# Where VectorE turns the adjacency matrix of the odd iterations in a fused conv, message-passing and GIN kernel

## The chip, the cores and the metric

One core of a Trainium2 chip runs the whole kernel. The metric is the device time of one execution in microseconds (us); the lower, the better.

## What is computed

The input is x of 32 graphs with 256 nodes of 128 features, and adj, a 0/1 matrix of 256 x 256 for each graph. Two layers follow each other, each with a residual sum and a layernorm. Cut to what matters:

```python
# layer 0, on x
h      = relu(bn1(conv1x1(x)));  x_conv = relu(bn2(conv17(h)) + x)
s      = x @ w_se.T + b_se;      A = exp(-|s_n - s_m|^2) * adj
x_nmp  = A @ relu(x @ w_msg.T + b_msg)
r, z   = sigmoid(gi_r + gh_r), sigmoid(gi_z + gh_z)     # gi of [x_conv, x_nmp], gh of x
x      = layernorm(x + (1 - z) * tanh(gi_n + r * gh_n) + z * x)
# layer 1
h      = (1 + eps) * x + adj @ x
x      = layernorm(x + relu(h @ W1 + b1) @ W2 + b2)
```

adj enters twice: as the mask on A in layer 0, and in the sum over neighbours in layer 1. Both want it with the neighbour on the partitions, that is, turned.

## The kernel before

The 32 graphs are worked in 16 pairs, one pair in each iteration i = 0 to 15 (PAIRS = 16); the last iteration is written out as a tail. Layer 0 of pair i and layer 1 of pair i-1 share iteration i. The 17-tap convolution works on quads (two pairs, q = i // 2) by seven evaluation points, so even and odd iterations do different parts of it: `point_minus`, `point_plus` and `point_infinite` are its products on TensorE, `conv_pair` and `conv_sum` the sums over them on VectorE, `v_other`, `v_unit_first`, `v_unit_last`, `v_differences` and `v_infinite` the evaluation of the next quad's input on VectorE, and `v_first`/`v_second` the split of it in two parts by ScalarE and VectorE.

There is no planner. Each engine has its own program, an order written out by hand, and semaphores between them; an engine does its instructions strictly in that order and waits where a semaphore isn't there yet. What matters around the change:

- **VectorE, head of an iteration** (L1196 to L1215): `state_out(i-1)` (L1085, L1087: yT), layernorm statistics of both layers (L1094, L1100, `join_halves`), then, in odd iterations and in iteration 0, `turn_adj(i)`, then `split_x` of the pair three ahead (L942), `conv_pair` (L1010, L1011; in odd iterations the pair of point 0 of the next quad, which waits for `plus_done` of TensorE), and `mask(i)` (L1067), which multiplies exp of the distances in PSUM by adjT.
- **VectorE, rest of an even iteration** (L1216 to L1238): `v_infinite`, `conv_sum(q, 1)`, `v_second(q, 3)`, `v_unit_first(q+1)`, `conv_pair(q, 2)`, `xn_second`, `agg_second`, `conv_sum(q, 2)`, `conv_out_infinite(q)` (L1031, the infinite point's addition), `conv_second(i)` (L1036, which writes xc_lo and waits for xc_hi, which ScalarE makes at L727 from the result of L1031), `v_differences`, `v_unit_last`, and then `new_gate(i)` (L1077), which waits for ScalarE's r_t (L740).
- **VectorE, end of an odd iteration** (L1251): `turn_adj(i+1)` for the even iteration that follows. Iteration 14 also does its `turn_adj(15)` there.
- `turn_adj(i)` (L1052) is one instruction, a transpose of 32 x 32 blocks of adj_sq into adjT (L1059). It waits for the DMA of adj_sq and, from i = 2, for `agg_done` of i-1, since adjT is two buffers used in turn. SyncE loads the matrix of i+2 (L446) once `adj_turned` says that the buffer is free.
- **TensorE, odd iteration** (L1663 on): `turn_lr`, `point_minus`, `turn_y(i)` (L1576, waits for yT), `distances(i)` (L1523), `point_plus` (ends in L1355), `x_gates`, `first_conv` (ends in L1473; not in iteration 13), `neighbours(i)` (L1559 on amask, which waits for `mask(i)`), `aggregate` (L1559 on adjT, waits for x1 of ScalarE's L769), `x_reset_gate`, `point_minus(ahead, 1)` (waits for ScalarE's ghn, L735, and v_lo), `gin_hidden`, `nmp_gates`, `conv_gates` (waits for xc_lo), `messages`, `gin_out`.
- **GpSimd**: `scale_shift` (L555, L557, L559) turns the layernorm terms into scale and shift, on which ScalarE's `ln1_apply` (L769) waits.

Of the kernel before, what the change touches and what calls it, by code (L numbers as in the profile page):

```python
# [13 lines left out]
def build_program(nc, x, adj, w_se, b_se, conv1_w, bn1_g, bn1_b, bn1_m, bn1_v, conv2_w, bn2_g, bn2_b, bn2_m,  # L14
# [15 lines left out]
    PAIRS = B // BP  # L30
# [63 lines left out]
    with ExitStack() as ctx:  # L94
# [278 lines left out]
        def head(i):  # L373
            return i + AHEAD if i + AHEAD < PAIRS else None
# [4 lines left out]
        def ln_slots(i):  # L379
            return BOTH_SLOTS if i >= 2 else LN1_SLOTS  # L380
# [547 lines left out]
        def _(dve):  # L928
# [22 lines left out]
            def padded(tile, at, n=2):  # L951
                return tile[:, at:at + 4 * VN].rearrange("c (j s) -> c j s", s=4)[:, :, 0:n]

            def v_pair(q, a, step):
                dve.wait_ge(v_step, step)
                if q >= 1:

                    dve.wait_ge(v_split, 4 * (q - 1) + a + 1)
                dve.scalar_tensor_tensor(v_t[:, plus(a), :], ev[:, :, 0], ALPHAS[a], ev[:, :, 1],
                                         ALU.mult, ALU.add)  # L960
                dve.scalar_tensor_tensor(v_t[:, minus(a), :], ev[:, :, 0], -ALPHAS[a], ev[:, :, 1],  # L961
                                         ALU.mult, ALU.add).then_inc(v_ready, 1)
# [14 lines left out]
            def v_other(q, a):  # L977
                dve.wait_ge(v_step, STEPS * q + 3)
                dve.scalar_tensor_tensor(ev[:], padded(g1, 0), -0.25 if a == 1 else -4.0, padded(g1, 2),
                                         ALU.mult, ALU.add).then_inc(v_step, 1)  # L980
                v_pair(q, a, STEPS * q + 3 + a)
# [45 lines left out]
            def conv_out_infinite(q):  # L1027
                dve.wait_ge(inf_done, q + 1)
                dve.wait_ge(y_added, 3 * q + 3)
                at = yc[q % 2][:].rearrange("c k (b s j e) -> c (k b) s j e", b=BP, s=2, e=2)[:, :, 1, :, 1]  # L1030
                dve.scalar_tensor_tensor(at, ps[:, POINT_BANK[INF], 0:HALF].rearrange("c (b j) -> c b j", b=4),  # L1031
                                         bn_scale[:, 1:2], at, ALU.mult, ALU.add).then_inc(conv_added, 1)

            def conv_second(i):
                dve.wait_ge(xc_hi_ready, i + 1)
                dve.scalar_tensor_tensor(xc_lo[:], yc[(i // 2) % 2][:, i % 2, :], 0.0, xc_hi[:].bitcast(F32),  # L1036
                                         ALU.max, ALU.subtract).then_inc(xc_ready, 1)
# [14 lines left out]
            def turn_adj(i):  # L1052
                dve.wait_ge(adj_loaded[i % 2], 16 * (P // SQ) * (i // 2 + 1))
                if i < 2:

                    dve.wait_ge(u_ready, 3)
                else:
                    dve.wait_ge(agg_done, i - 1)
                dve.transpose(adjT[i % 2][:].rearrange("c t (g n) -> c t g n", n=SQ),  # L1059
                              adj_sq[i % 2][:].rearrange("n (g c t) -> n t g c", c=SQ, t=2)).then_inc(adj_turned, 1)  # L1060
# [21 lines left out]
            def state_out(i):  # L1082
                dve.wait_ge(z_tanh, i + 1)
                dve.wait_ge(d_ready, i + 1)
                dve.scalar_tensor_tensor(d[:], z_t[:], 1.0, d[:], ALU.add, ALU.mult).then_inc(e_ready, 1)  # L1085
                dve.wait_ge(e_ready, i + 1)
                dve.scalar_tensor_tensor(yT[:], xT[i % T_RING][:], 4.0, d[:], ALU.mult, ALU.subtract)\  # L1087
                    .then_inc(y_ready, 1)

            def ln1_tiles(n):  # L1090
                bank = y_bank(n, WHOLE)
                dve.wait_ge(y_turned, n)
                for t in range(TILES):
                    ins = dve.bn_stats(st[:, t, :], ps[:, bank, t * P:(t + 1) * P])  # L1094
                return ins

            def ln2_tiles(n):
                dve.wait_ge(y2_ready, n)
                for t in range(TILES):
                    ins = dve.bn_stats(st[:, TILES + t, :], y2[:, t, :])  # L1100
                return ins

            def join_halves(n, slots, ins):
                ins.then_inc(ln_stats, 1)
                dve.wait_ge(ln_stats, n)
                dve.tensor_tensor(half[:, slots], st[:, slots, 1], st[:, slots, 4], ALU.subtract)
                dve.tensor_tensor(var[:, slots], st[:, slots, 2], st[:, slots, 5], ALU.add).then_inc(ln_sums, 1)
                dve.tensor_tensor(mean[:, slots], st[:, slots, 1], st[:, slots, 4], ALU.add)
                dve.wait_ge(ln_sums, n)
                dve.tensor_tensor(sq[:, slots], half[:, slots], half[:, slots], ALU.mult)  # L1110
                dve.scalar_tensor_tensor(var[:, slots], var[:, slots], 1.0 / D, ln_eps[:, slots],
                                         ALU.mult, ALU.add).then_inc(ln_terms, 1)
                dve.wait_ge(ln_terms, n)
                dve.scalar_tensor_tensor(var[:, slots], sq[:, slots], 0.25, var[:, slots], ALU.mult, ALU.add)\
                    .then_inc(ln_var, 1)

            def agg_second(n):
                dve.wait_ge(h_hi_ready, n)
                dve.tensor_tensor(h_lo[:], ps[:, A1, :], h_hi[:].bitcast(F32), ALU.subtract).then_inc(h_ready, 1)
# [73 lines left out]
            for i in range(PAIRS - 1):  # L1193
                q, even = i // 2, i % 2 == 0
                ahead = q + 1 if not even and q + 1 < QUADS else None
                if i >= 1:  # L1196
                    state_out(i - 1)
                if i >= 2:
                    ins = ln2_tiles(i - 1)
                if i >= 1:  # L1200
                    ins = ln1_tiles(i)
                    join_halves(i, ln_slots(i), ins)
                if i == 0:
                    split_wave(6)
                    conv_pair(0, 1)
                    split_wave(7)
                if i == 0 or not even:
                    turn_adj(i)
                if head(i) is not None:
                    split_x(head(i))  # L1210
                if even and i >= 1:
                    conv_pair(q, 1)
                elif ahead is not None:
                    conv_pair(ahead, 0)
                mask(i)  # L1215
                if even:  # L1216
                    v_infinite(q)
                    conv_sum(q, 1)
                    if i == 0:
                        split_wave(8)  # L1220
                        split_wave(9)
                    v_second(q, 3)
                    if i >= 1 and q + 1 < QUADS:
                        v_unit_first(q + 1)
                    conv_pair(q, 2)
                    xn_second(i)
                    if i == 0:
                        split_wave(10)
                    if i >= 1:
                        agg_second(i)  # L1230
                    conv_sum(q, 2)
                    conv_out_infinite(q)
                    conv_second(i)
                    if i == 0:
                        v_unit_first(1)
                    if q + 1 < QUADS:
                        v_differences(q + 1)
                        v_unit_last(q + 1)  # L1238
                else:
                    if ahead is not None:  # L1240
                        v_other(ahead, 1)
                        v_second(ahead, 1)
                    xn_second(i)
                    agg_second(i)
                    if ahead is not None:
                        conv_sum(ahead, 0)
                    conv_second(i)
                    if ahead is not None:
                        v_other(ahead, 2)

                if not even or i == PAIRS - 2:  # L1251
                    turn_adj(i + 1)
                new_gate(i)
                if even and q + 1 < QUADS:
                    v_second(q + 1, 0)
                if message(i) is not None and message(i) < SEEDED:
                    message_out(message(i))
                if ahead is not None:
                    v_second(ahead, 2)
                if i + 1 < PAIRS and head(i + 1) is not None:  # L1260
                    turn_x(head(i + 1))
                if i >= 1:
                    ln2_residual(i)
# [527 lines left out]
```

## Time and profile before

| | |
|---|---|
| median of 3 runs | 409.94 us (409.62 to 411.55) |
| the profiled execution, its own time | 409.67 us |
| its span, first to last instruction | 407.9 us |
| mean granted TensorE clock | 0.996 of full speed |
| busy: TensorE 385.2 us, VectorE 335.1 us, ScalarE 260.2 us, GpSimd 161.7 us | 94%, 82%, 64%, 40% of the span |

All times in the rows below are microseconds from the start of the span. A row of the timeline gives the start, the duration, the engine (PE is TensorE's matmuls, PEld its weight loads, DVE is VectorE, ACT ScalarE, POOL GpSimd, SPq SyncE's DMA issues), the line in the kernel, the operation with what it writes and reads, and, in brackets, how long the engine was idle ahead of it and what ended that. "issue" there means that the profile found no releaser.

### The profile page before, as it was taken

The numbers are of one execution on the slowest core, as the hardware profiler recorded it, in microseconds if no ns is written. First come the engines' busy times: TensorE is split into PE (matmuls) and PEld (weight loads), VectorE is DVE, ScalarE is ACT, GpSimd is POOL, SyncE is SP. The second block draws the span as 40 slices with busy tenths as digits, with TensorE's granted clock in tenths as the row PEclk, the third lists the DMA queues.
The fourth block names the chain that finished last, engine by engine and source line by source line (L and its number), as shares of the span: only waits on it lengthen the run. The fifth ranks groups of instructions, "written<-read, shape, count | busy, mean of one in ns | idle before, by whom it ended". The sixth has DMA issues, their size and how long they took to land.

```text
span 407.9 us, 6912 instructions
## 1 busy us (share of the span) xinstructions
PE 385.2 (94%) x2302; PEld 336.6 (83%) x2302; DVE 335.1 (82%) x728; ACT 260.2 (64%) x525; POOL 161.7 (40%) x323
## 2 busy tenths in 40 slices
PE   6999987999999999999999999999999999999984
PEld 6889866888889888888889888888889888888753
DVE  6799888798979788798969888798978878785796
ACT  3566465758675777757675777757676676647253
POOL 5142033381615524281614524281624615280624
PEclk9999999999999999999999999999999999999998
DMA  7922112120304012130313012300122002000001
GB/s 224 220 35 49 31 27 53 18 60 27 74 31 80 26 29 51 39 65 27 63 44 77 26 28 53 78 2 26 24 55 53 1 28 53 27 0 27 1 26 53
DMA packets 66441, 19.47 MB, mean 48 GB/s; under 512 B 59699, under 2 KB 66246, under 8 KB 66278
## 3 DMA queue, kind: packets, MB, share of 16 engines
q1 hardware_dynamic: 66110, 17.77, 18.7%
q10 hardware_dynamic: 168, 1.12, 0.8%
q0 software_dynamic: 128, 0.13, 0.3%
q8 instruction: 19, 0.31, 0.3%
q14 instruction: 16, 0.13, 0.1%
HBM read 14.82 MB, written 4.19 MB: 47 GB/s over the span
## 4 chain that ended last, share of the span: by engine, by line
PE 82%; DVE 9%; issue 4%; ACT 2%; DMA 1%; POOL 1%; POOLq 0%; DVEq 0%
PE ps L1353 15%; PE ps L1355 14%; PE ps L1354 14%; PE ps L1559 14%; PE ps L1613 7%; PE ps L1489 3%; PE ps L1576 2%; PE ps L1523 2%; PE ps L1602 2%; PE ps L1600 2%; PE ps L1601 2%; DMA late<-in_L_gnn_conv_w_dram 1%; DVE yT L1087 1%; DVE d L1085 1%; PE ps L1471 1%
## 5 line engine op out<-in xcount | busy, mean ns | idle before, releaser
L1353 PE MATMUL ps<-v_hi,w_hi 128*128 128x256 f32 x272 | 81.9, 301 | 1.9 <-DVE v_lo L995 1.9
L1354 PE MATMUL ps<-v_lo,w_hi 128*128 128x256 f32 x272 | 77.5, 285 | 0.0
L1355 PE MATMUL ps<-v_hi,w_lo 128*128 128x256 f32 x272 | 77.5, 285 | 0.0
L594 POOL TENSOR_TENSOR d<-xT,n_t 128x512 f32<-128x512 f32 x15 | 19.1, 1272 | 109.7 <-ACT n_t L746 109.7
L1353 PEld LDWEIGHTS ps<-v_hi,w_hi 128*128 128x128 f32 x272 | 51.3, 189 | 4.8 <-DVE v_lo L995 2.1
L1354 PEld LDWEIGHTS ps<-v_lo,w_hi 128*128 128x128 f32 x272 | 51.4, 189 | 0.8
L1355 PEld LDWEIGHTS ps<-v_hi,w_lo 128*128 128x128 f32 x272 | 51.4, 189 | 0.0
L564 POOL TENSOR_TENSOR late<-x,b_row 128x512 f32<-128x512 f32 x14 | 18.1, 1290 | 56.0 <-DVE v_t L961 51.4
L1559 PE MATMUL ps<-amask,msg 128*128 128x256 f32 x128 | 31.3, 387 | 5.8 <-issue 4.2
L1023 DVE SCALAR_TENSOR_TENSOR yc<-m_pm,ls,yc 128x512 f32<-128x512 f32 x48 | 33.8, 747 | 0.0
L1559 PEld LDWEIGHTS ps<-amask,msg 128*128 128x128 f32 x128 | 23.0, 189 | 12.6 <-issue 10.1
L1613 PE MATMUL ps<-gin,hidden 128*128 128x128 f32 x256 | 31.5, 276 | 0.7 <-ACT hidden L787 0.4
L570 POOL TENSOR_TENSOR adjT<-adjT,diag 128x512 f32<-128x512 f32 x16 | 20.3, 1269 | 28.0 <-DVE yT L1087 27.8
L1559 PE MATMUL ps<-adjT,x 128*128 128x256 f32 x128 | 30.3, 380 | 0.9 <-DVE x L1286 0.9
L1613 PEld LDWEIGHTS ps<-gin,hidden 128*128 128x128 f32 x256 | 30.0, 192 | 1.4 <-ACT hidden L923 0.7
L769 ACT ACTIVATE x<-ps,shift,rstd 128x128 f32<-128x128 f32 x56 | 21.1, 457 | 15.4 <-POOL shift L559 15.4
L995 DVE TENSOR_TENSOR v_lo<-v_t,v_hi 128x552 fp32r<-128x552 f32 (+1 forms) x32 | 21.3, 667 | 11.0 <-ACT v_hi L714 10.9
L1559 PEld LDWEIGHTS ps<-adjT,x 128*128 128x128 f32 x128 | 24.2, 190 | 4.4 <-DVE x L1286 1.0
L557 POOL TENSOR_TENSOR rstd<-var,minus_half 128x8 f32<-128x8 f32 (+1 forms) x16 | 26.9, 1684 | 0.0
L714 ACT ACTIVATE v_hi<-v_t 128x552 fp32r<-128x552 f32 (+1 forms) x32 | 19.6, 613 | 9.4 <-DVE v_t L961 9.4
L795 ACT ACTIVATE late<-late,shift,rstd 128x128 f32<-128x128 f32 x60 | 24.6, 485 | 1.1 <-POOL shift L559 1.1
L703 ACT ACTIVATE ps<-ps 128x1024 f32<-128x1024 f32 x16 | 16.1, 1008 | 13.8 <-PE ps L1523 13.8
(208 smaller groups left out, 1052.9 us busy)
## 6 DMA issues: line engine op xcount, KB each, us to landing
adj_sq<-in_adj_dram SPq DMA_DIRECT2D x64, 128.0 KB, 2.8
out_dram<-late SPq DMA_DIRECT2D x15, 256.0 KB, 2.1
x_in<-in_x_dram SPq DMA_DIRECT2D x48, 64.0 KB, 2.4
late<-in_L_gnn_conv_w_dram ACTq DMA_DIRECT2D x1, 1088.0 KB, 5.4
x_in<-in_x_dram SPq DMA_DIRECT2D x4, 256.0 KB, 6.2
ih_nat<-in_L_gnn_w_ih_dram SPq DMA_DIRECT2D x1, 384.0 KB, 4.2
gin<-in_L_gnn_W_dram SPq DMA_DIRECT2D x2, 128.0 KB, 3.5
out_dram<-late SPq DMA_DIRECT2D x2, 128.0 KB, 1.7
```

The lines of the kernel that those rows point to most:

```text
L557: pool.tensor_tensor(rstd[:, slots], var[:, slots], minus_half[:, slots], ALU.pow).then_inc(ln_rstd, 1)
L570: pool.tensor_tensor(at, at, diag[:].unsqueeze(1).unsqueeze(1).to_broadcast([P, 2, BP, P]), ALU.add)\
L714: act.activation(v_hi[:, vs, :], v_t[:, vs, :], ACT.Copy).then_inc(v_hi_ready, 1)
L769: ins = act.activation(x1[:, t, :], ps[:, bank, t * P:(t + 1) * P], ACT.Identity, bias=shift[:, t:t + 1], scale=rstd[:, t:t + 1])
L795: ins = act.activation(out_tile(i)[:, t, :], y2[:, t, :], ACT.Identity, bias=shift[:, TILES + t:TILES + t + 1], scale=rstd[:, TILES + t:TI ...
L995: dve.tensor_tensor(v_lo[:, vs, :], v_t[:, vs, :], v_hi[:, vs, :].bitcast(F32), ALU.subtract)\
L1023: ins = dve.scalar_tensor_tensor(sums(q, p1), pm, ls[:, p1, a:a + 1], sums(q, p1), ALU.mult, ALU.add)
L1353: pe.matmul(dst, w_hi[:, block_, :], moving_hi, start=start, stop=False)
L1354: pe.matmul(dst, w_hi[:, block_, :], moving_lo, start=False, stop=False)
L1355: return pe.matmul(dst, w_lo[:, block_, :], moving_hi, start=False, stop=stop)
L1559: ins = pe.matmul(ps[:, bank, k * N:(k + 1) * N].rearrange("c (p n) -> c p n", p=2), stationary[:, 2 * k + t, :], columns, start=(t == 0), ...
L1613: ins = pe.matmul(ps[:, bank, t * P:(t + 1) * P], hidden[:, h, t * P:(t + 1) * P], gin2[:, h, :], start=(h == 0), stop=(h == 1))
```

## The change

The transposes of iterations 0 and 1 stay at the head of their own iteration, and those of the even iterations stay at the end of the odd iteration ahead of them. Those of iterations 3, 5, 7, 9, 11 and 13 go from the head of their own iteration to the even iteration ahead, between `conv_out_infinite(q)` and `conv_second(i)`. That of iteration 15 goes from the end of iteration 14 to the same place in iteration 14. No instruction is added or removed, and the order of the transposes among themselves is the same.

```diff
-                if i == 0 or not even:
+                if i < 2:
                     turn_adj(i)
                 if head(i) is not None:
                     split_x(head(i))
...
                     conv_sum(q, 2)
                     conv_out_infinite(q)
+                    if i >= 2:
+
+                        turn_adj(i + 1)
                     conv_second(i)
...
-                if not even or i == PAIRS - 2:
+                if not even:
+
                     turn_adj(i + 1)
                 new_gate(i)
```

## Rows read from the trace of the kernel before

**Rows 1.** The page, part 1: busy time, share of the span, instructions.
```profile
PE 385.2 (94%) x2302; PEld 336.6 (83%) x2302; DVE 335.1 (82%) x728; ACT 260.2 (64%) x525; POOL 161.7 (40%) x323
```

**Rows 2.** Chain of work that ended last, in order of time: start, us, what.
```profile
110.00 0.55 issue
...
294.90 0.55 issue
...
340.45 0.69 issue
```

**Rows 3.** Timeline of VectorE, head of iteration 3.
```profile
106.85 1.24 DVE L1059 STREAM_TRANSPOSE adjT<-adj_sq 128x1024 f32<-128x1024 f32 x1
108.01 0.65 DVE L942 TENSOR_TENSOR x_lo<-xT,x_hi 128x512 fp32r<-128x512 f32 x1
108.58 0.41 DVE L1010 SCALAR_TENSOR_TENSOR m_pm<-m_minus,ps 128x256 f32<-128x256 f32 x1
...
109.25 1.21 DVE L1067 TENSOR_TENSOR amask<-ps,adjT 128x1024 f32<-128x1024 f32 x1
```

**Rows 4.** Timeline of TensorE's matmuls, iteration 3.
```profile
104.24 0.28 PE L1355 MATMUL ps<-v_hi,w_lo 128*128 128x256 f32 x1
...
107.64 0.29 PE L1355 MATMUL ps<-v_hi,w_lo 128*128 128x256 f32 x1
...
109.38 0.39 PE L1472 MATMUL ps<-x_lo,conv_hi 128*128 128x512 f32 x1
109.61 0.40 PE L1473 MATMUL ps<-x_hi,conv_lo 128*128 128x512 f32 x1
```

**Rows 5.** Timeline of ScalarE, iteration 3.
```profile
104.56 0.38 ACT L720 ACTIVATE m_minus<-ps 128x256 f32<-128x256 f32 x1 [0.29 <-PE ps L1355]
...
105.93 1.01 ACT L703 ACTIVATE ps<-ps 128x1024 f32<-128x1024 f32 x1 [0.47 <-PE ps L1523]
...
108.97 1.50 ACT L769 ACTIVATE x<-ps,shift,rstd 128x128 f32<-128x128 f32 x4 [1.50 <-POOL shift L559]
...
112.02 0.66 ACT L714 ACTIVATE v_hi<-v_t 128x552 fp32r<-128x552 f32 x1 [0.61 <-DVE v_t L961]
...
113.07 0.68 ACT L735 ACTIVATE ghn<-ps,cols 128x512 f32<-128x512 f32 x1
```

**Rows 6.** Timeline of VectorE, iteration 13.
```profile
339.15 0.42 DVE L1010 SCALAR_TENSOR_TENSOR m_pm<-m_minus,ps 128x256 f32<-128x256 f32 x1
```

**Rows 7.** Timeline of TensorE's matmuls, iteration 13.
```profile
338.77 0.29 PE L1355 MATMUL ps<-v_hi,w_lo 128*128 128x256 f32 x1
```

**Rows 8.** Timeline of VectorE, end of iteration 4.
```profile
141.06 0.48 DVE L1031 SCALAR_TENSOR_TENSOR yc<-ps,bn_scale,yc 128x256 f32<-128x256 f32 x1
142.24 0.69 DVE L1036 SCALAR_TENSOR_TENSOR xc_lo<-yc,xc_hi 128x512 fp32r<-128x512 f32 x1 [0.70 <-ACT xc_hi L727]
...
145.38 0.69 DVE L1077 SCALAR_TENSOR_TENSOR u<-r_t,ghn 128x512 f32<-128x512 f32 x1 [0.50 <-ACT r_t L740]
```

**Rows 9.** Timeline of TensorE's weight loads: iteration 4, the first of conv_gates.
```profile
143.53 0.19 PEld L1353 LDWEIGHTS ps<-xc_hi,w_hi 128*128 128x128 f32 x1
```

**Rows 10.** Timeline of TensorE's weight loads, iteration 3: neighbours and point_minus(ahead, 1).
```profile
110.53 1.59 PEld L1559 LDWEIGHTS ps<-amask,msg 128*128 128x128 f32 x8 [0.95 <-issue]
...
114.55 0.19 PEld L1353 LDWEIGHTS ps<-v_hi,w_hi 128*128 128x128 f32 x1
```

**Rows 11.** Timeline of GpSimd, iterations 3, 4 and 14: scale_shift.
```profile
107.01 1.65 POOL L557 TENSOR_TENSOR rstd<-var,minus_half 128x8 f32<-128x8 f32 x1
108.73 0.21 POOL L559 TENSOR_TENSOR shift<-neg_mean,rstd 128x8 f32<-128x8 f32 x1
...
129.59 2.06 POOL L557 TENSOR_TENSOR rstd<-var,minus_half 128x8 f32<-128x8 f32 x1
...
361.91 0.66 POOL L559 TENSOR_TENSOR shift<-neg_mean,rstd 128x8 f32<-128x8 f32 x1
```

**Rows 12.** Timeline of SyncE's queue, iteration 3.
```profile
108.11 2.61 SPq L451 DMA_DIRECT2D adj_sq<-in_adj_dram  x4
```

## The prediction
> **What bounds the kernel now.** I read the page first: TensorE is busy 94% of the span, VectorE 82% [rows 1], so a gap in TensorE's row costs time and VectorE's work counts only where TensorE waits for it. Then the chain of work that ended last. It is TensorE nearly throughout, and the same pattern comes back with every pair of iterations; one of its few gaps is "issue" of 0.55 us ahead of L1559, once in each odd iteration from 3 to 11 (five times, of which the first and the last are shown), and 0.69 us in iteration 13 [rows 2]. "Issue" hides a releaser here, so I went to the timelines of iteration 3. TensorE's last matmul ahead of `neighbours` starts at 109.61, its 512-column matmuls stand 0.23 us apart (109.38 to 109.61), so the next could start at 109.84 [rows 4]. VectorE's `mask` runs 109.25 to 110.46 [rows 3], and the weight load of `neighbours` starts at 110.53 [rows 10], 0.07 us after it. So TensorE waits for the mask and loses about 0.72 us. Ahead of the mask stands VectorE's own queue without a gap: the transpose at 106.85, split_x, conv_pair, mask [rows 3]. exp, the mask's other input, is ready at 105.93 + 1.01 = 106.94 [rows 5], early. The transpose that is moved thus lies on the path in the odd iterations.
>
> **What leaves the odd iterations.** The transpose takes 1.24 us and the next instruction starts 1.16 us after it (106.85 to 108.01) [rows 3]. The mask doesn't gain all of that, since conv_pair between them needs the end of point_plus, which is TensorE's: its last matmul there starts at 107.64 and lasts 0.29, so it ends at 107.93 [rows 4]. What a reader of TensorE's result sees is told by ScalarE's copy, which starts at 104.56 after a matmul that ends at 104.24 + 0.28 = 104.52 [rows 4, 5]: 0.04 us. So conv_pair starts at 107.97 instead of 108.58 [rows 3], 0.61 us earlier (split_x, from 106.85 on, is done by 107.5). This is what is late next. The mask follows at its old distance and ends at 109.85, `neighbours` starts 0.61 us earlier too, and its first matmul 0.11 us behind the 109.84 at which TensorE is free. Five iterations (3, 5, 7, 9, 11) at 0.61 give 3.05 us.
>
> Iteration 13 has no split_x and no first_conv, and there conv_pair already starts at 339.15 [rows 6], while point_plus ends at 338.77 + 0.29 = 339.06 [rows 7]; with 0.04 that is 339.10. The gain is 0.05 us, however large its gap of 0.69. Iterations 1 and 15 gain nothing: 1 keeps its transpose where it was, and 15's was at no mask's head before.
>
> Bounds for the gain of one of the five: below, 0 (something else would hold the mask); above, 0.72, if the signal of point_plus came early enough for TensorE not to wait at all. I take 0.61, worked out from the nearest row.
>
> Does the 0.61 last to the end of the iteration? Behind `neighbours`, TensorE next meets x1 (L769), ready at 108.97 + 1.50 = 110.47; `aggregate` comes after the 1.59 us of weight loads of `neighbours`, so at 110.53 - 0.61 + 1.59 = 111.51 [rows 5, 10]: 1.04 us to spare. Then `point_minus(ahead, 1)` wants ghn, ready at 113.07 + 0.68 = 113.75 [rows 5], at 114.55 - 0.61 = 113.94 [rows 10]: 0.19, less 0.07 for the signal, leaves 0.12 even if ScalarE gained nothing. It does gain, since its v_hi waited 0.61 us for VectorE's v_t [rows 5], which comes earlier with the mask. I cost this at nothing. From there on all waits hang on TensorE's own results and move with it.
>
> **What arrives in the even iterations.** In iteration 4, L1031 runs 141.06 to 141.54, and xc_lo starts at 142.24 after 0.70 us of waiting for ScalarE's xc_hi [rows 8]. The transpose starts at about 141.46 (VectorE overlaps two neighbours by 0.08 us: 106.85 + 1.24 = 108.09 against 108.01 [rows 3]) and lets xc_lo start at 142.62, which is 0.38 us later than now. It ends at 143.31; the first weight load of conv_gates stands at 143.53 without a wait [rows 9]. That leaves 0.22 us, or 0.15 with 0.07 for the signal. Cost: nothing, and each further 0.1 us of delay past those 0.15 costs 0.1 us in each of seven iterations (2 to 14). Behind xc_lo, v_differences and v_unit_last are 0.38 us later; then VectorE waits 0.50 us for r_t ahead of L1077 [rows 8], so 0.12 of that wait is left and new_gate starts when it did. ScalarE's split of v_unit_last's result comes after that same r_t in its order, and VectorE's result is there by 145.3, just as r_t ends. In iteration 14 those two steps are absent.
>
> **The waits that move.** turn_adj's wait for agg_done stands behind agg_second, which needs the same sum, so it is met. Its wait for the load of the matrix is met too: the load for iteration 5 is issued at 108.11 now and its issues take 2.61 us [rows 12], and the moved transpose is at 141.46. Queued behind those waits are xc_lo and the first steps of the next quad. Freeing adj_sq earlier lets SyncE issue the four DMAs of the next matrix some us earlier, behind its loads of x and ahead of a store that waits for ScalarE anyway; nobody waits for either. Cost: nothing.
>
> **Sum.** 3.05 + 0.05 = 3.10 us. The profiled execution took 409.67 us; its span is 407.9, and the 1.8 around it don't change. It would take 406.6. It stands 0.27 below the median of the runs, 409.94, which would become 406.8.
>
> **Rival 1: GpSimd's layernorm chain takes the mask's place.** With the transpose gone, split_x starts at 106.85, right where the power of scale_shift starts (107.01). In iteration 3 that power runs under the transpose and takes 1.65 us; in iteration 4, where split_x runs at its start, 2.06 [rows 11]. So I expect 0.41 us more here, and shift, x1, and what follows on ScalarE later by as much. VectorE's v_t was 0.61 us behind in that chain and 0.12 was spare at ghn [rows 5, 10], so it costs only from 0.73 us on. A small instruction behind it can be stretched as well, shift takes 0.66 us in iteration 14 and 0.21 in iteration 3 [rows 11], 0.45 more: together 0.86, 0.13 over the point, in five iterations 0.7 us. That gives 407.5, and if the delay were 1.0 us, 408.2. Against it: at its new time, near 109.1, shift would meet the mask (108.6 to 109.85), which has one input in PSUM; in iteration 3 shift was as short as 0.21 beside conv_pair, which reads PSUM too [rows 3, 11]. The Trainium skill has the rule behind this (SBUF — State Buffer, Who interferes with whom): a VectorE instruction with two inputs in SBUF contends with a GpSimd instruction that reads SBUF, and the second to come waits for the whole of the first. By that rule split_x, of 0.65 to 0.71 us, can hold the power up by no more than its own length, which would leave the sum as it is; the trace shows 0.41.
>
> **Rival 2: the mask isn't what holds `neighbours`.** Then nothing is gained, 409.9. For it stands only the word "issue". Against it, the distance of 0.07 us from the mask's end to the weight load, which I found in all six of these iterations.
>
> **Rival 3, slower: xc_lo comes too late.** The place is the even iterations' conv_gates, the point 0.15 us beyond the 0.38 that I expect. If nothing of the transpose went into the 0.70 us of waiting, xc_lo would start 1.16 later than now, at 143.40, end at 144.09, and TensorE would load at 144.16 instead of 143.53 [rows 8, 9]: 0.63 us in seven iterations, 4.4, less the 3.1 gained: 411.2. For it: the margin of 0.15 is thin. Against it: VectorE has nothing else to wait for at 141.46, xc_hi is made by ScalarE meanwhile, and the transpose waits for nothing of ScalarE's.
>
> **How the numbers follow.** Chances: my forecast 0.79, rival 1 0.09, rival 2 0.07, rival 3 0.05. What a measurement of this kernel can tell from no change is about 0.5%, 2.05 us: faster means below 407.9. My forecast and most of rival 1 lie below: 0.85. Rival 2 and the rest of rival 1: 0.10. Rival 3: 0.05. The range: the upper bound of the gain, 5 x 0.72 + 0.05 = 3.65, gives 406.3, and 0.3 for the spread of the runs makes 406.0; above it takes in rival 1 to 408.2. It leaves out rivals 2 and 3.
>
> **What would show it.** In the changed profile the gap ahead of L1559 in iterations 3 to 11 is gone but for 0.1 us or less, and some 0.6 us is left in 13; L1010 in odd iterations starts right behind a matmul's end, with a short wait of VectorE for TensorE ahead of it; xc_lo in even iterations has no wait for ScalarE left and conv_gates no wait for xc_lo; the power takes 2.06 in odd iterations as well; an odd iteration from 3 to 11 is 0.61 us shorter and an even one as long as before. Wrong would be: a wait of TensorE ahead of conv_gates or point_minus(ahead, 1), or a gap of 0.5 that stays.

## The result, and the profile after

| | before | after |
|---|---|---|
| median | 411.27 us (20 executions, 409.56 to 413.08) | 408.62 us (20 executions, 406.83 to 410.75) |
| ratio | | 0.9933, 95% interval 0.9917 to 0.9949 |
| the profiled execution, its own time and span | 409.67, 407.9 us | 408.55, 406.7 us |

The change makes the kernel 0.67% faster, which is clear of noise. One thing is needed to read every number below: the executions of both kernels lie in three groups some 1.6 us apart, at 409.7, 411.3 and 412.7 before and at 407.0, 408.6 and 410.3 after (medians of the groups; 6, 10 and 4 executions before, 6, 9 and 5 after). Of these, the lower two differ between the kernels by 2.7 us (409.70 - 406.99; 411.30 - 408.65), and 2.7 is the gain; the highest, with 4 and 5 executions, differ by 2.4. The two profiled executions lie in different groups, which is why their spans differ by only 1.2 us.

The head of iteration 3 on VectorE in the profile after, answering to [rows 3]:

```profile
105.48 0.69 DVE L1087 SCALAR_TENSOR_TENSOR yT<-xT,d 128x512 f32<-128x512 f32 x1
...
108.51 0.71 DVE L942 TENSOR_TENSOR x_lo<-xT,x_hi 128x512 fp32r<-128x512 f32 x1
109.68 0.42 DVE L1010 SCALAR_TENSOR_TENSOR m_pm<-m_minus,ps 128x256 f32<-128x256 f32 x1 [0.46 <-issue]
110.02 0.42 DVE L1011 SCALAR_TENSOR_TENSOR m_pm<-ps,m_minus 128x256 f32<-128x256 f32 x1
110.36 1.22 DVE L1067 TENSOR_TENSOR amask<-ps,adjT 128x1024 f32<-128x1024 f32 x1
```

and TensorE's matmuls there (the lines of its functions stand 3 further down in the changed kernel), answering to [rows 4]:

```profile
109.30 0.29 PE L1358 MATMUL ps<-v_hi,w_lo 128*128 128x256 f32 x1
...
111.27 0.40 PE L1476 MATMUL ps<-x_hi,conv_lo 128*128 128x512 f32 x1
111.67 0.67 PE L1562 MATMUL ps<-amask,msg 128*128 128x256 f32 x2
```

The transpose is gone from the queue, and a new wait stands ahead of conv_pair: 0.46 us. It ends at 109.68, just after the last matmul of point_plus ends at 109.30 + 0.29 = 109.59. The profile has no releaser for it here ("issue"), but it names one for the same wait in iteration 13, that matmul:

```profile
338.02 0.42 DVE L1010 SCALAR_TENSOR_TENSOR m_pm<-m_minus,ps 128x256 f32<-128x256 f32 x1 [1.09 <-PE ps L1358]
```

```profile
337.64 0.29 PE L1358 MATMUL ps<-v_hi,w_lo 128*128 128x256 f32 x1
```

In iteration 3, `neighbours` is free to start at 111.27 + 0.23 = 111.50 and starts at 111.67, so 0.17 us of the old 0.72 is left. Counted from the start of yT (103.83 before, 105.48 here), `neighbours` came after 6.73 us and comes after 6.19: 0.54 us gained. From one yT to the next, iterations 3, 5, 7, 9 and 11 took 22.59 us and take 22.04; iteration 13 took 22.04 and takes 22.04; the even ones took 23.63 and take 23.63. Five times 0.54 is the 2.7.

The end of iteration 4, on VectorE, answering to [rows 8]:

```profile
142.16 0.48 DVE L1031 SCALAR_TENSOR_TENSOR yc<-ps,bn_scale,yc 128x256 f32<-128x256 f32 x1
142.56 1.23 DVE L1059 STREAM_TRANSPOSE adjT<-adj_sq 128x1024 f32<-128x1024 f32 x1
143.72 0.65 DVE L1036 SCALAR_TENSOR_TENSOR xc_lo<-yc,xc_hi 128x512 fp32r<-128x512 f32 x1
...
146.47 0.69 DVE L1077 SCALAR_TENSOR_TENSOR u<-r_t,ghn 128x512 f32<-128x512 f32 x1 [0.17 <-ACT r_t L740]
```

and the first weight load of conv_gates, answering to [rows 9]:

```profile
144.62 0.19 PEld L1356 LDWEIGHTS ps<-xc_hi,w_hi 128*128 128x128 f32 x1
```

xc_lo no longer waits for ScalarE, since the transpose fills that wait; it ends at 144.37, 0.25 us ahead of the load. Of the 0.50 us wait ahead of L1077, 0.17 is left. Both covers held.

GpSimd's power in iteration 3, answering to [rows 11], and what follows on ScalarE, answering to [rows 5]:

```profile
108.67 2.06 POOL L557 TENSOR_TENSOR rstd<-var,minus_half 128x8 f32<-128x8 f32 x1
```

```profile
111.04 1.51 ACT L769 ACTIVATE x<-ps,shift,rstd 128x128 f32<-128x128 f32 x4 [1.92 <-POOL shift L559]
...
113.34 0.68 ACT L714 ACTIVATE v_hi<-v_t 128x552 fp32r<-128x552 f32 x1
...
114.36 0.72 ACT L735 ACTIVATE ghn<-ps,cols 128x512 f32<-128x512 f32 x1
```

The power takes 2.06 us where it took 1.65 (in iteration 13, which has no split_x, it takes 1.65 in both kernels), and ScalarE's wait of 0.61 us ahead of v_hi has been used up. ghn is ready at 115.08; the load of `point_minus(ahead, 1)` stands at 115.67 without a wait.

Where the groups come from is seen in iteration 1, whose order the change leaves alone. `neighbours` there, before:

```profile
64.35 1.97 PE L1559 MATMUL ps<-amask,msg 128*128 128x256 f32 x8 [0.87 <-DVE amask L1067]
```

and after:

```profile
64.32 3.61 PE L1562 MATMUL ps<-amask,msg 128*128 128x256 f32 x8 [0.87 <-DVE amask L1067]
```

The same eight matmuls start within 0.03 us of each other and end 1.6 us later. The busy time by stretch of the profile after has the reason; its columns are the stretch, its length, busy time and instructions of TensorE, its weight loads, VectorE, ScalarE and GpSimd, then the granted TensorE clock (1.00 is full speed), the share of the DMA engines and GB/s:

```profile
62.00:64.00 2.00, 0.97 (x3) 0.48 (x3) 2.00 (x4) 1.48 (x5) 1.92 (x10) 1.00 0.27 61
64.00:66.00 2.00, 1.68 (x4) 1.36 (x5) 1.73 (x4) 1.17 (x4) 1.11 (x4) 0.62 0.83 189
66.00:68.00 2.00, 2.00 (x6) 1.60 (x5) 0.73 (x1) 0.49 (x2) 0.00 (x0) 0.53 0.05 12
68.00:70.00 2.00, 2.00 (x11) 1.71 (x10) 0.69 (x1) 1.41 (x3) 0.00 (x0) 1.00 0.00 0
```

The granted clock falls to 0.62 and 0.53 on average in the two stretches, that is, to the level of 1.2 GHz for most of them, and is back at 1.00 (2.4 GHz) after 68. The profile of before has 1.00 in the same four. TensorE stood idle for 1.21 us ahead of `first_conv` and for 0.87 ahead of `neighbours` before the fall, in both kernels.

### The profile page after: what moved, and what is told of

It is laid out like the page before. It is cut to its first block, busy times and chain, and to the rows that moved or that the text cites. A ratio compares the mean times of both kernels' runs of the same rounds, so it can differ in the third digit from the quotient of the medians.

```text
span 406.7 us, 6912 instructions
## 1 busy us (share of the span) xinstructions
PE 387.4 (95%) x2302; PEld 338.4 (83%) x2302; DVE 334.8 (82%) x728; ACT 259.9 (64%) x525; POOL 163.8 (40%) x323
## 4 chain that ended last, share of the span: by engine, by line
PE 82%; DVE 8%; issue 3%; DMA 2%; ACT 2%; POOL 1%; SPq 1%; POOLq 0%; DVEq 0%
PE ps L1356 15%; PE ps L1562 14%; PE ps L1357 14%; PE ps L1358 14%; PE ps L1616 7%; PE ps L1492 3%; PE ps L1579 2%; PE ps L1526 2%; DMA se_nat<-in_L_gnn_w_se_dram 2%; PE ps L1605 2%; PE ps L1603 2%; PE ps L1604 2%; DVE yT L1087 1%; DVE d L1085 1%; PE ps L1437 1%
## 5 line engine op out<-in xcount | busy, mean ns | idle before, releaser
L1562 PE MATMUL ps<-amask,msg 128*128 128x256 f32 x128 | 32.9, 402 | 3.0 <-issue 1.4
L1562 PEld LDWEIGHTS ps<-amask,msg 128*128 128x128 f32 x128 | 23.9, 197 | 10.2 <-issue 7.3
L557 POOL TENSOR_TENSOR rstd<-var,minus_half 128x8 f32<-128x8 f32 (+1 forms) x16 | 29.0, 1810 | 0.0
```

The costliest lines, as they stand in the source:

```text
L557: pool.tensor_tensor(rstd[:, slots], var[:, slots], minus_half[:, slots], ALU.pow).then_inc(ln_rstd, 1)
L1562: ins = pe.matmul(ps[:, bank, k * N:(k + 1) * N].rearrange("c (p n) -> c p n", p=2), stationary[:, 2 * k + t, :], columns, start=(t == 0), ...
```

## The experiments

All times are compared by groups where they can be, the lowest group first. Each ratio is to the kernel before.

**e1, e10: the changed kernel again.**

> The changed kernel once more, as the base of the other three. If the gain is 0.54 us in each of iterations 3, 5, 7, 9 and 11 and nothing else, this is 2.7 us under the kernel before, where executions with the same number of clock drops are compared. The executions of both kernels lie in groups some 1.6 us apart (before: 409.6, 411.3, 412.8; after: 406.9, 408.6, 410.2). Theory D: each step is one fall of TensorE's granted clock, which in the profile after came at neighbours of iteration 1 and made its 8 matmuls last 3.4 us instead of 1.8; then the profile's own time says where a fall is to be found, none at 406.9, one at 408.6. Rival: the steps come from the start-up (DMA), and a profile at 408.6 may be without a fall.

Measured: median 408.51 us (12 executions), ratio 0.9938, 0.991 to 0.9966; groups at 406.9, 408.5 and 410.0, with 2, 7 and 2 executions. The twelfth, which is the profiled one, took 538.48 us: its granted clock was 0.65 in every stretch from 6 us to the end of TensorE's work (0.656 on average over the span). It lies in none of the groups and is left out of the ratio. Theory D therefore is not tested by this profile; e10 tests it.

> The changed kernel once more, for a profile and for the groups beside e9 on one chip. Theory D: if its own time is near 406.9 the profile has no stretch at 1.2 GHz, near 408.6 one (iteration 1), near 410.2 two, the second at the end of iteration 0, where e3 has it.

Measured: median 409.29 us (10 executions), ratio 0.9964, 0.9931 to 0.9997; one execution at 407.0, four near 408.5, three near 409.8 and two in a fourth group, 411.36 and 411.79. The last is the profiled one. Its busy time by stretch:

```profile
9.00:14.00 5.00, 4.10 (x17) 3.42 (x18) 3.56 (x11) 2.68 (x7) 1.23 (x2) 0.66 1.02 214
57.00:62.00 5.00, 5.00 (x32) 4.98 (x30) 1.97 (x3) 2.92 (x7) 2.12 (x2) 0.66 0.34 54
67.00:72.00 5.00, 4.48 (x13) 3.70 (x14) 3.15 (x6) 2.94 (x6) 1.32 (x5) 0.66 0.36 81
72.00:76.00 4.00, 4.00 (x27) 3.63 (x26) 2.64 (x5) 1.27 (x3) 0.00 (x0) 1.00 0.02 4
```

Three stretches with a fallen clock, and 411.79 - 406.98 = 4.8 us over the lowest execution, 1.6 for each. The number of falls while TensorE works and the group of the profile's own time agree in every profile but e1's: none before, in e8 and in e9, one after and in e2, e3, e4, e6 and e7, two in e5, three here. The DMA start-up as the cause of the steps is out for these profiles, since the steps stand where the clock is. What starts a fall is another question; one of the three here, at 10 us, lies in the start-up, with the DMA share at 1.02.

**e2: only the transposes of iterations 13 and 15 are moved.**

```diff
-                if i < 2:
+                if i < 2 or (not even and i < 13):
                     turn_adj(i)
...
-                    if i >= 2:
+                    if i >= 12:
```

> Only the transposes of iterations 13 and 15 are moved. My theory (conv_pair waits for point_plus in 13, and nothing waits for 15's): the same as the kernel before, within 0.1 us. Rival (the gap of 0.69 us ahead of neighbours in 13 closes, as the transpose of 1.16 leaves the queue): 0.6 us faster than before.

Measured: median 411.68 us (12 executions, lowest 409.79), ratio 1.0019, 0.9997 to 1.0041; the groups start at 409.8, 411.2 and 412.7, as before. Iteration 13 takes 22.03 us, as before. The gap of 0.69 us in 13 was never the transpose's to give; these two moves are worth nothing.

**e3: iteration 1's transpose in the wait for the turned y.**

```diff
                 if i >= 1:
                     state_out(i - 1)
+                if i == 1:
+                    turn_adj(1)
...
-                if i < 2:
+                if i == 0:
                     turn_adj(i)
```

> As the changed kernel, but iteration 1's transpose goes from the head of its iteration into VectorE's wait of 1.45 us for the turned y, right behind yT. Theory: x_lo and the mask of iteration 1 come 1.16 us earlier, TensorE's gaps there shrink by as much, and the span falls by 1.1 us against the changed kernel. Theory D adds: the long idle of TensorE ahead of neighbours of iteration 1 is what the clock falls after; with a shorter one the upper groups of times become rarer or vanish, so the median falls by up to 2.8. Rival: the clock falls there whatever the gap, the groups keep their shares and the median falls by 1.1. Rival 2: the transpose is on the path to the layernorm terms and nothing is gained.

Measured: median 407.19 us (6 executions: 405.59, and five from 407.01 to 407.44), ratio 0.99, 0.9862 to 0.9937. By groups 1.2 to 1.3 us faster than the changed kernel (405.6 against 406.9 in e1, but with one execution; 407.3 against 408.5), 1.1 expected. The profiled execution, 407.44 us, has its fall elsewhere:

```profile
56.00:60.00 4.00, 4.00 (x23) 4.00 (x22) 2.54 (x3) 2.19 (x6) 1.37 (x2) 0.57 0.42 66
60.00:64.00 4.00, 3.72 (x18) 2.33 (x16) 3.39 (x14) 1.55 (x3) 1.86 (x4) 1.00 0.58 131
```

Here it comes at 56, behind a wait of TensorE of 1.90 us for v_lo that ends at 54.66. Theory D's forecast that the falls get rare with a shorter gap at iteration 1 did not come true: by their times, five of six executions have one. None of the six has two, which is too few to say that this group is gone.

**e4: the mask ahead of conv_pair in odd iterations from 3 on.**

```diff
+                if not even and i >= 3:
+                    mask(i)
-                elif ahead is not None:
+                if ahead is not None:
                     conv_pair(ahead, 0)
-                mask(i)
+                if even or i < 3:
+                    mask(i)
```

> As the changed kernel, but in odd iterations from 3 on the mask goes ahead of conv_pair. Theory (after the change the mask is held by conv_pair, which is held by the end of point_plus): the mask runs while point_plus ends, and neighbours starts without a gap: 0.17 us in each of five iterations and 0.7 to 0.8 us in iteration 13, 1.6 us faster than the changed kernel. Rival: neighbours also needs conv_pair, whose bank it writes, so that the gap only changes its releaser: 0.0 to 0.3 us.

Measured: median 405.58 us (6 executions, lowest group 404.7 to 405.0), ratio 0.9871, 0.9835 to 0.9906: 2.0 us faster than the changed kernel by groups, 1.6 expected. Odd iterations take 21.78 us instead of 22.04 and iteration 13 takes 21.11 instead of 22.04: 5 x 0.26 + 0.93 = 2.2. There, on VectorE, then on TensorE:

```profile
335.65 1.23 DVE L1067 TENSOR_TENSOR amask<-ps,adjT 128x1024 f32<-128x1024 f32 x1
336.79 0.41 DVE L1010 SCALAR_TENSOR_TENSOR m_pm<-m_minus,ps 128x256 f32<-128x256 f32 x1
```

```profile
337.54 0.40 PE L1361 MATMUL ps<-x_hi,w_lo 128*128 128x512 f32 x1
337.78 1.89 PE L1565 MATMUL ps<-amask,msg 128*128 128x256 f32 x8
339.50 0.81 PE L1565 MATMUL ps<-adjT,x 128*128 128x256 f32 x3
```

and the same two products in iteration 5 of the changed kernel:

```profile
157.34 1.97 PE L1562 MATMUL ps<-amask,msg 128*128 128x256 f32 x8
159.15 1.89 PE L1562 MATMUL ps<-adjT,x 128*128 128x256 f32 x8
```

`neighbours` follows 0.24 us behind the last matmul, without a wait. So conv_pair's wait for point_plus is what held the mask after the change, in 13 as in the others. The saving of 0.26 is larger than the gap of 0.17, because `neighbours` itself is shorter when nothing holds its first load: 339.50 - 337.78 = 1.72 us from its start to that of `aggregate`, against 1.81.

**e7: the same order of mask and conv_pair in the kernel before.**

The diff is that of e4, on the kernel before.

> The kernel before, transposes where they were, with only the mask ahead of conv_pair in odd iterations from 3 on. Theory: neighbours needs the mask and the end of conv_pair, and both stand in one queue behind the transpose; whichever is last ends at the same time, so this is within 0.1 us of the kernel before in iterations 3 to 11. In 13 conv_pair ends 0.3 us earlier than the mask did at most. In all within 0.5 us. Rival (only the mask counts): it comes 0.67 us earlier, 3.4 us faster.

Measured: median 412.03 us (12 executions, lowest group 410.1 to 410.5), ratio 1.0011, 0.999 to 1.0031. Odd iterations take 22.64 instead of 22.59 us, iteration 13 22.19 instead of 22.04: together 0.4 slower. TensorE's row in iteration 3 names what ends its wait ahead of `neighbours`, where [rows 2] had "issue":

```profile
112.34 1.53 PE L1562 MATMUL ps<-amask,msg 128*128 128x256 f32 x6 [0.60 <-DVE m_pm L1011]
```

It is the second instruction of conv_pair, which now stands last in the queue. In the kernel before, the mask stood last and TensorE loaded 0.07 us behind its end. So `neighbours` needs both ends, and changing places alone moves neither the sum of the queue nor its last end. The order of e4 pays only once the transpose is gone, and the transpose pays in full only with the order of e4.

**e5: the transpose behind xc_lo.**

```diff
-                    if i >= 2:
-
-                        turn_adj(i + 1)
                     conv_second(i)
+                    if i >= 2:
+                        turn_adj(i + 1)
```

> As the changed kernel, but in even iterations the transpose stands behind conv_second (xc_lo) instead of ahead of it, so it no longer lies in VectorE's wait for xc_hi. Theory: all 1.16 us of it go into VectorE's queue ahead of new_gate, whose wait for r_t has 0.50 us; 0.66 us late, which comes through n_t, d and yT to turn_y of the odd iteration, less the slack of d on GpSimd (some 0.3 us): 0.3 us in each of seven iterations, 2 to 2.5 us slower than the changed kernel in like groups of times. Rival: the rest of iteration hides it and it is within 0.3 us of the changed kernel, so that the place ahead of xc_lo was worth nothing.

Measured: median 410.62 us (12 executions, lowest group 408.6 to 408.8), ratio 0.9976, 0.9955 to 0.9997: 1.8 us slower than the changed kernel by groups, 2 to 2.5 expected. Even iterations from 2 to 12 take 23.93 instead of 23.63 us, six times 0.30; iteration 14 loses nothing. The place in the wait for xc_hi is worth two thirds of the change.

**e6: 0.43 us more work ahead of xc_lo.** It adds one addition on VectorE into `junk`, a new tile that nobody reads; the output is computed as before.

```diff
+        junk = sb("junk", [P, T])
...
                         turn_adj(i + 1)
+                        dve.tensor_tensor(junk[:, 0:384], xT[i % T_RING][:, 0:384], xT[i % T_RING][:, 0:384], ALU.add)
                     conv_second(i)
```

> As the changed kernel, with one more VectorE addition of 384 columns (about 0.48 us from start to start) between the transpose and xc_lo of iterations 2 to 14. Theory: the profile after has xc_lo ready 0.26 us ahead of the weight load that wants it, 0.19 with the signal, so 0.3 us of the 0.48 stop TensorE in each of seven iterations: 2.0 us slower than the changed kernel, and the profile shows TensorE waiting for xc_lo. Rival: the margin is larger than the records say, and less than 0.5 us is lost.

Measured: median 409.88 us (12 executions, lowest 408.12), ratio 0.9966, 0.9946 to 0.9987: 1.2 to 1.4 us slower than the changed kernel by groups, 2.0 expected. Iterations 2 to 10 take 23.79 us, 0.16 more, 12 takes 24.14, 0.51 more, and 14 as long as before; in 12 VectorE's L1032 waits 0.46 us ahead of all this, for a cause that is not shown here. In iteration 4 the weight load waits:

```profile
145.09 0.19 PEld L1357 LDWEIGHTS ps<-xc_hi,w_hi 128*128 128x128 f32 x1 [0.32 <-DVE xc_lo L1037]
```

xc_lo ends at 145.03, and the load follows at 145.09. The load waits 0.32 us, but TensorE's matmuls lose only 0.16: in the changed kernel this load stands at 144.62 and its matmul starts at 144.85, so it had 0.23 us to give. The margin of the changed kernel is thus some 0.3 us (0.46 us later, 0.16 lost), not the 0.19 that the load's row gave.

**e8: e3 and e4 together.**

> The changed kernel with both: iteration 1's transpose in the wait for the turned y, and the mask ahead of conv_pair in odd iterations from 3 on. Theory: the two add up, 1.2 + 2.2 = 3.4 us under the changed kernel, 6.1 under the kernel before: 403.5 us in executions without a fall of the clock, 405.0 with one, none with two. Rival: they share a wait and the sum is 2.5 or less.

Measured: median 403.76 us (4 executions: 403.67, 403.67, 403.85, 405.41), ratio 0.982, 0.9792 to 0.9847. 3.2 us under the changed kernel by groups, 3.4 expected, and the fastest version here: it beats both kernels. Iteration 1 takes 22.17 us, against 23.27 in the profile before, where the clock didn't fall either. Its profiled execution, 403.67 us, has no fall:

```profile
56.00:60.00 4.00, 4.00 (x31) 3.70 (x31) 3.39 (x7) 2.46 (x7) 1.45 (x2) 1.00 0.42 68
60.00:64.00 4.00, 3.02 (x12) 1.91 (x12) 3.90 (x13) 2.75 (x6) 3.17 (x8) 1.00 0.58 131
64.00:68.00 4.00, 4.00 (x21) 3.51 (x21) 2.36 (x5) 3.63 (x8) 1.73 (x8) 1.00 0.00 0
```

**e9: e8, with TensorE's wait for v_lo in iteration 0 made shorter as well.** The diff is against e8.

```diff
                     if i == 0:
                         v_unit_first(1)
-                    if q + 1 < QUADS:
+                    if i == 0:
+                        v_unit_last(1)
+                        v_differences(1)
+                        v_second(1, 0)
+                    if 0 < i and q + 1 < QUADS:
...
-                if even and q + 1 < QUADS:
+                if even and i > 0 and q + 1 < QUADS:
                     v_second(q + 1, 0)
```

> As e8, and in iteration 0 VectorE does v_unit_last, v_differences and the split v_second(1, 0) ahead of new_gate, so that TensorE's wait of 1.9 us for v_lo at 52.7 shrinks to about 0.5. In e3 the one fall of the clock came 1.4 us behind that gap. Theory D: with both gaps short the clock has no long idle to fall after; nearly all executions lie in one group, at the 403.5 of e8 or up to 0.5 under it. Rival: the clock falls in the first part of the kernel in about half of the executions whatever the gaps, and the groups stay as in e8.

Measured: median 404.33 us (4 executions: 403.83, 404.32, 404.34, 405.5), ratio 0.9877, 0.9852 to 0.9902. The wait for v_lo falls from 1.90 to 0.64 us, and TensorE then waits 1.09 us for yT, which is made later: the gap has moved, and nothing is gained over e8. No execution has a fall: the four spans are 402.0, 402.0, 402.1 and 402.3 us, one group, and the 405.5 has its additional time outside its span of 402.1. That is what Theory D forecast, but it is no proof. e8 and e9 together have a fall in 1 of 8 executions (the 405.41 of e8, span 403.6) and e3 in 5 of 6, though e3 and e8 don't differ ahead of iteration 3. Whether shorter gaps make the falls rare stays open; that needs more executions than were made.

## Why the prediction missed its range, step by step

- **What bounds the kernel**: right. TensorE's gap ahead of `neighbours` was held by VectorE's queue with the transpose in it (periods of 22.59 to 22.04 us; e7 shows that the end of conv_pair, in the same queue, holds `neighbours` too).
- **What is late next, conv_pair behind point_plus**: right (the new wait in the head of iteration 3; e4 takes it away and gains what is left).
- **The size of the gain in the odd iterations, 0.61**: it was 0.54. The term that was off, for 0.05 of the 0.07, is the 0.04 us between the end of a matmul and the start of its reader, which I took from ScalarE's copy. For VectorE it is 0.09, in iteration 3 (109.59 to 109.68) as in 13. In 13 the same 0.05 us more took the whole 0.05 us that I had counted. So 2.7 instead of 3.1 us.
- **Even iterations cost nothing**: right, with xc_lo 0.25 us ahead of the load where I had 0.22, and new_gate with 0.17 us to spare where I had 0.12. e5 and e6 price the two covers. The price beyond the cover was too high: it was to start 0.15 us later, and by e6 it starts some 0.3 us later.
- **The waits that move** cost nothing: right. SyncE's load of the next matrix goes from right behind the transpose to right behind the loads of x, and no engine waits for it.
- **GpSimd's chain (rival 1)**: its mechanism came true to the hundredth, 2.06 us for the power, and its price stayed at nothing, because the delay of 0.41 is below the 0.73 at which it costs. The control is iteration 13, without split_x: 1.65 us. Shift wasn't stretched under the mask (0.20 us). The rule of the Trainium skill (SBUF — State Buffer, Who interferes with whom), by which the delay can't exceed the length of split_x, fits as a bound: 0.41 against 0.71, of which 0.55 were still to run when the power began (108.51 + 0.71 - 108.67). Rivals 2 and 3 are out.
- **The sum's last step failed, and it is what put the measurement, 408.6, outside the range of 406.0 to 408.2.** I set the gain against 409.94, the median of three executions, and allowed 0.3 us for the spread of the runs. The three were 409.62, 409.94 and 411.55, a spread of 1.9 us: by their groups, two without a fall of TensorE's clock and one with a fall, 1.6 us higher. Over 20 executions most have at least one, in both kernels, and the median of before is 411.27. Of the 1.78 us between 406.84 and 408.62, this base makes 1.33 (411.27 - 409.94), and the gain, 2.65 by the medians instead of 3.10, makes 0.45. For executions without a fall the 406.8 stands against 407.0 measured, but that is partly luck: the base was 0.24 us above their group's 409.70 and the gain 0.4 too large, and the two errors cancel in part. As a ratio the prediction was 406.84 / 409.94 = 0.9924, inside the measured interval. A range for the time had to hold the other groups: 1.6 us up for one fall, 3.3 for two.

## What to carry to other kernels

An instruction taken out of a queue gives back only the time up to the next thing that the queue waits for. Look for it by the end times of the other engines, and then look whether two neighbours in the queue can change places: here the order mask, then conv_pair gained another 2.2 us after the move and lost 0.4 without it. The best place for moved work is a wait of the same engine for another engine; 0.7 us of such a wait took 1.16 us of transpose, and the 0.3 to 0.5 us of slack behind it the rest. Before predicting a time from a few runs, ask whether they lie in one group. Two close together and a third 1.6 us or more away, where the whole forecast is a gain of 3.1, is a spread that belongs in the range.

## What the runs showed of the hardware that I had not expected

TensorE's granted clock fell to its lower level (1.2 GHz) for a few microseconds in most executions (by their groups, 14 of 20 of either kernel) of a kernel that otherwise runs at 2.4 GHz. In the profile after and those of e2, e4, e6 and e7 it did so at 64 us; in e3 at 56; in e5 at 55 and 65; in e10 at 10, 58 and 68. Each fall costs 1.6 us, and every one came within some 2 us of TensorE's waits early in the kernel (0.87 to 1.90 us long); behind the 0.7 us gaps of the odd iterations none was seen. (After its last matmul the clock falls in every profile, which costs nothing and isn't counted here.) The same kernel has executions with none and with three, so the waits alone don't decide it, and what else does isn't shown here. Nor is it shown why one execution, the profiled one of e1, had a granted clock of 0.65 nearly throughout and took 538.48 us.
